# A dynamic 3x3 convolution on eight cores: the output product as three float32r products of high and low parts

## The chip, the cores and the metric

The kernel runs on one Trainium2 chip, on all 8 cores. Each core takes four of the 32 images, and no core waits for another. The time is the device time of the slowest core in microseconds. One core has five engines with a queue of instructions each: TensorE (PE in the profile, with PEld for its weight loads), VectorE (DVE), ScalarE (ACT), GpSimd (POOL) and SyncE (SP, which here only starts transfers). They are tied together by semaphores alone. In this kernel everything an engine does stands in one queue, written out by hand, and is taken in that order.

## The reference

For each image of 256 channels and 48x48 pixels the input is normalised in 32 groups, projected to 64 channels (`f`), convolved with a 3x3 kernel whose weights are computed from the image itself, projected back to 256 channels and added to the input. Cut to what matters:

```python
f = relu(einsum('oc,nchw->nohw', Wc, x) + bc)            # 1x1, 256 -> 64
gk1 = relu(mean(x, axis=(2, 3)) @ Wc.T + bc)
g_kern = (gk1[:, :, None] * Wkk + bkk).reshape(N, Cm, 3, 3)
xm = x.reshape(N, C, 3, 16, 3, 16).max(axis=(3, 5))
sk = relu(einsum('oc,nckl->nokl', Wc, xm) + bc)
dynW = relu(einsum('oj,ncjkl->nockl', Wck, stack([g_kern, sk], 2)) + bck)
y = vmap(conv_one)(f, dynW) + b_ad                        # 3x3, 64 -> 64, weights per image
out = einsum('oc,nchw->nohw', Wf, y) + bf                 # 1x1, 64 -> 256
return x + out                                            # x here is the raw input
```

In the reference the convolution's `x` is the group-normalised one.

## The kernel before, in words

An image is cut into an upper and a lower half of 24 rows, which lie on lanes 0 to 63 and 64 to 127, and into three chunks `c` of 8 rows each per half, 384 pixels. The 256 channels are two halves `t` of 128. `n` is the image, 0 to 3, and `LAST` is 3. The steps for an image are:

- statistics of the input: ACT sums (L410) and sums squares (L419) over a channel half, 2304 pixels each; DVE does this for two of the eight halves (L604). PE joins them in groups (`group_means`, `group_squares`), DVE makes the normalised weights `wcn_t` (`normalise`).
- maxima of the nine blocks: DVE, `outer_maxima` (L620) and `middle_maxima` (L626). PE projects them (`project_features`, L812), DVE adds the bias (`pooled_features`, L652, sets `relu_ready`), and the convolution's weights follow: on DVE for the images 0 and 1, on POOL for the images 2 and 3 (`weight_sums`, L370 and L373, then `weights_low`, L386), with ACT between them (`weights_high`, `weights_full`).
- the projection `project` (L839) in fp32 into three banks of PSUM. ACT takes it out twice (`f_high` as f16, `f_full` as f32), DVE or POOL subtract for `f_lo`. SP copies both to `even_stack` and `odd_stack` by four transfers (`stack`), which PE awaits with `stacked`.
- the convolution of chunk `c`, `conv(n, c)`: `conv_first`, nine f16 products of 128x128 (L876), and `conv_second`, twelve of 128x64 in pairs (L888), all in one bank of PSUM. `conv_ready` (L857 to L861) lets it begin when the bank's last reader is done.
- `y_out(n, c)` on ACT (L495) takes the bank out as `Y` in f32 and sets `y_ready`.
- `unit(n, c, t)`: PE multiplies `Y` by the output weights in f32 (L916), one product for each half of the lanes. DVE adds bias and input in place (L689, two instructions a unit) and sets `result`; SP stores. Units alternate between two pairs of banks, and PE waits for `result` of the unit before in the same pair. One pair (`F_PAIR`) is also part of the projection's banks.

There are 12 chunks and 24 units on a core. What decides the order of the work is the order of the calls at the end of each engine's function. On PE the units of image n-1 stand between the convolutions of image n: `units(n-1, 0)`, `conv(n, 0)`, `units(n-1, 1)`, `project(n+1)`, `conv(n, 1)`, `group_means(n+2)`, `units(n-1, 2)`, `conv(n, 2)`, `group_squares(n+2)`. For n = 1 the units of chunk 0 are split. `group_means(n)` waits among others for `relu_ready` of n, that is, for `pooled_features(n-1)`. On ACT the order for n = 1 is `own_stats(3, 0)` (both sums of a channel half), `y_out(1, 0)`, `bias(2)`, `own_mean(3, 1)`, `f_high(2)`, `f_full(2)`, `own_variance(3, 1)`, `y_out(1, 1)`, `spread_square(3)`, `weights_high(2)`, `weights_full(2)`, `y_out(1, 2)`.

Of the kernel before, what the change touches and what calls it, by code (L numbers as in the profile page):

```python
# [44 lines left out]
P = 128  # L45
HALVES = 2
# [3 lines left out]
CM = 64  # L50
# [63 lines left out]
def build(nc, x, consts, out):  # L114
    N = x.shape[0]
    ctx = ExitStack()
    with ctx:
        def sb(name, shape, dt=F32):
            return ctx.enter_context(nc.sbuf_tensor(name, shape, dt))
# [49 lines left out]
        odd_stack = sb("odd_stack", [P, N, FROWS, PITCH], F16)  # L169
        Y = sb("Y", [P, N, HPIX])  # L170
        ps = ctx.enter_context(nc.psum_tensor("ps", [P, 8, BANK], F32))
# [46 lines left out]
        conv_mm = sem("conv_mm")  # L218
        y_ready = sem("y_ready")
        out_mm = sem("out_mm")  # L220
        result = sem("result")
# [107 lines left out]
        def _(pool):  # L329
# [27 lines left out]
            def output_weights():  # L357

                pool.wait_ge(bias_mm, 1)
                nc.gpsimd.tensor_scalar(wft[:], wft[:], bnd[:, 5:6], bnd[:, 13:14], ALU.mult, ALU.mult) \  # L360
                    .then_inc(out_weights, 1)

# [35 lines left out]
        def _(act):  # L398
# [93 lines left out]
            def y_out(n, c):  # L492

                act.wait_ge(conv_mm, CHUNKS * n + c + 1)
                nc.scalar.activation(Y[:, n, CPIX * c:CPIX * (c + 1)], ps[:, conv_bank(n, c), 0:CPIX],  # L495
                                     ACT.Identity).then_inc(y_ready, 1)
# [49 lines left out]
        def _(dve):  # L546
# [127 lines left out]
            def f_low(n):  # L674
# [4 lines left out]
                    .then_inc(f_lo_ready, 1)  # L679

            def unit(n, c, t):

# [40 lines left out]
            middle_maxima(2, 0)  # L723
            f_low(1)
            weights_low(1)
            unit(0, 0, 0)
            middle_maxima(2, 1)
            outer_maxima(2, 0)
            unit(0, 0, 1)
            normalise(2)  # L730
            units(0, 1)
            outer_maxima(2, 1)
            for n in range(1, N):
                if n > 1:
                    units(n - 1, 0)
                    if n < LAST:
                        for t in range(HALVES):
                            outer_maxima(n + 1, t)
                    units(n - 1, 1)
                if n < LAST:  # L740
                    gain_part(n + 1)
                    pooled_features(n + 1)
                units(n - 1, 2)
                if n + 2 < N:
                    for t in range(HALVES):
                        middle_maxima(n + 2, t)
                    normalise(n + 2)
            for c in range(CHUNKS):
                units(LAST, c)

        @block.tensor
        def _(pe):
# [104 lines left out]
            def conv_ready(n, c):  # L857

                pe.wait_ge(f_hi_ready, n + 1)
                if n > 0:  # L860
                    pe.wait_ge(y_ready, CHUNKS * n + c - 1)  # L861

# [35 lines left out]
            def unit(n, c, t):  # L898


                pe.wait_ge(out_weights, 1)
                pe.wait_ge(bias_known, HALVES)
# [6 lines left out]
                if before:  # L909
                    pe.wait_ge(result, made[before])  # L910
                elif bank == OUT_BANK:

                    pe.wait_ge(y_ready, CHUNKS)
                for q in range(PAR):
                    lanes = slice(CM * q, CM * (q + 1))
                    nc.tensor.matmul(ps[:, bank + q, 0:CPIX], wft[lanes, t, :],  # L916
                                     Y[lanes, n, CPIX * c:CPIX * (c + 1)], start=True, stop=True).then_inc(out_mm, 1)
                units_done[0] += 1
# [100 lines left out]
```

## Time and profile before

| | |
|---|---|
| three runs, us | 118.59, 118.66, 117.89 |
| median, us | 118.59 |
| span of the profiled execution, slowest core (core 5), us | 116.3 |
| spans of its eight cores, us | 106.6 to 116.3 |
| PE busy | 102.3 us, 88% of the span |
| DVE busy | 73.2 us, 63% |
| ACT busy | 54.7 us, 47% |
| POOL busy | 23.7 us, 20% |

The span goes from the first to the last instruction of a core. The page gives no device time of its own for the profiled execution; the median of the timed runs is 2.3 us above its span, and the working below adds this to a span. The busy time is a union: products that run side by side count once. The cores 4 to 7 form the second die.

### The profile page before, as it was taken

The page shows a single profiled execution, that of the slowest core. Times are in us where ns is not written, and L with a number is a line of the kernel's source. Part 1 is how long each engine was busy: PE and PEld are TensorE (multiplying, and loading weights), DVE is VectorE, ACT ScalarE, POOL GpSimd, SP SyncE. Part 2 cuts the span into 40 slices and gives each one's busy share as a digit, 9 for nine tenths or more (in the row PEclk, how much of TensorE's full clock was granted, in tenths as well). Part 3 has the DMA queues.
Part 4 walks back from the last instruction along what each step waited for, and adds up shares of the span by engine and source line. Part 5 has one row for each costly group of instructions (what it writes and reads, how often), then busy time and mean ns, then how long its engine had stood idle before and what let it go on. Part 6 is the DMA issues. An engine that isn't in the chain of part 4 may idle for free.

```text
span 116.3 us, 1738 instructions; the slowest of 8 cores (106.6 to 116.3 us)
## 1 busy us (share of the span) xinstructions
PE 102.3 (88%) x644; PEld 50.1 (43%) x644; DVE 73.2 (63%) x129; ACT 54.7 (47%) x96; POOL 23.7 (20%) x28
## 2 busy tenths in 40 slices
PE   0799169999998999999999999989999999979940
PEld 0445033455544764454535445426544444334410
DVE  0670878787959998989700969990042707396190
ACT  5005949979939669049999830110861010100100
POOL 8119900001000000000089140003874000000000
PEclk9999955898888888888888888888888888888885
DMA  5999999982398965406604460706137451619545
GB/s 120 178 279 299 348 352 330 336 311 69 102 187 190 285 247 125 114 0 271 269 7 119 119 271 0 276 3 267 27 92 234 155 228 49 271 64 395 217 188 218
DMA packets 6183, 22.12 MB, mean 190 GB/s; under 512 B 672, under 2 KB 928, under 8 KB 5280
## 3 DMA queue, kind: packets, MB, share of 16 engines
q1 hardware_dynamic: 6176, 22.02, 59.2%
q8 instruction: 5, 0.08, 0.3%
q14 instruction: 2, 0.02, 0.0%
HBM read 9.81 MB, written 9.44 MB: 166 GB/s over the span
## 4 chain that ended last, share of the span: by engine, by line
PE 71%; DVE 11%; DMA 10%; issue 2%; ACT 1%; SPq 1%; DVEq 1%
PE ps L876 18%; PE ps L916 16%; PE ps L888 13%; PE ps L839 13%; DMA X<-x 10%; DVE X L689 7%; PE ps L768 5%; PE ps L812 3%; DVE feats L620 1%; DVE strips L604 1%; PE ps L797 1%; PE ps L788 1%; PE ps L832 1%; ACT shares L441 1%; PE ps L799 1%
## 5 line engine op out<-in xcount | busy, mean ns | idle before, releaser
L689 DVE SCALAR_TENSOR_TENSOR X<-ps,out_bias,X 128x384 f32<-128x384 f32 x48 | 26.4, 609 | 23.7 <-PE ps L916 23.7
L916 PE MATMUL ps<-Y,const 64*128 64x384 f32 x96 | 23.3, 600 | 1.4 <-DVE X L689 1.4
L839 PE MATMUL ps<-X,wcn_t 128*64 128x384 f32 x96 | 21.4, 565 | 0.5 <-DVE X L689 0.5
L495 ACT ACTIVATE Y<-ps 128x384 f32<-128x384 f32 x12 | 5.9, 489 | 27.3 <-PE ps L888 27.2
L410 ACT ACTIVATE unused<-X 128x2304 bf16<-128x2304 f32 x6 | 12.7, 2114 | 7.9 <-DMA X<-x 7.9
L620 DVE TENSOR_REDUCE feats<-X 128x6 f32<-128x1536 f32 x8 | 13.8, 1737 | 0.0
L916 PEld LDWEIGHTS ps<-Y,const 64*128 64x128 f32 x96 | 9.3, 215 | 10.4 <-issue 10.4
L768 PE MATMUL ps<-f_hi 128*32 128x448 f16 x48 | 13.5, 441 | 0.0
L419 ACT ACTIVATE unused<-X,shift 128x2304 bf16<-128x2304 f32 x6 | 13.3, 2215 | 0.1
L839 PEld LDWEIGHTS ps<-X,wcn_t 128*64 128x64 f32 x96 | 8.9, 155 | 6.8 <-issue 4.9
L370 POOL TENSOR_TENSOR dyn_b<-const,pooled 128x768 f32<-128x768 f32 x2 | 3.0, 1490 | 42.8 <-DVE pooled L652 42.8
L888 PE MATMUL ps<-even_stack,dyn_hi 128*64 128x384 f16 x36 | 9.4, 375 | 0.0
L888 PE MATMUL ps<-odd_stack,dyn_hi 128*64 128x384 f16 x36 | 9.3, 375 | 0.0
L888 PE MATMUL ps<-even_stack,dyn_lo 128*64 128x384 f16 x36 | 9.2, 370 | 0.0
L888 PE MATMUL ps<-odd_stack,dyn_lo 128*64 128x384 f16 x36 | 9.2, 370 | 0.0
L876 PE MATMUL ps<-f_lo,dyn_hi 128*128 128x384 f16 x36 | 9.0, 370 | 0.0
L876 PE MATMUL ps<-f_hi,dyn_lo 128*128 128x384 f16 x36 | 8.8, 370 | 0.0
L876 PE MATMUL ps<-f_hi,dyn_hi 128*128 128x384 f16 x36 | 8.8, 369 | 0.0
L604 DVE BATCH_NORM_STATS2 strips<-X 128x6 f32<-128x384 f32 x12 | 5.9, 547 | 3.7 <-DMA X<-x 3.7
L470 ACT ACTIVATE f_hi<-ps,f_bias 128x1152 f16<-128x1152 f32 x4 | 4.9, 1221 | 6.5 <-PE ps L839 6.5
L768 PEld LDWEIGHTS ps<-f_hi 128*32 128x32 f16 x48 | 5.1, 114 | 6.5 <-issue 3.8
L626 DVE TENSOR_REDUCE feats<-X 128x3 f32<-128x768 f32 x8 | 7.4, 943 | 0.0
(91 smaller groups left out, 114.7 us busy)
## 6 DMA issues: line engine op xcount, KB each, us to landing
X<-x SPq DMA_DIRECT2D x7, 1152.0 KB, 13.7
out<-X SPq DMA_DIRECT2D x9, 768.0 KB, 3.9
out<-X SPq DMA_DIRECT2D x6, 384.0 KB, 3.0
X<-x SPq DMA_DIRECT2D x2, 576.0 KB, 10.7
even_stack<-f_hi SPq DMA_DIRECT2D x4, 169.0 KB, 2.7
odd_stack<-f_hi SPq DMA_DIRECT2D x4, 169.0 KB, 2.8
even_stack<-f_lo SPq DMA_DIRECT2D x4, 169.0 KB, 2.6
odd_stack<-f_lo SPq DMA_DIRECT2D x4, 169.0 KB, 2.8
```

The costliest lines, as they stand in the source:

```text
L410: nc.scalar.activation(unused[:], X[:, n, t, :], ACT.Identity, scale=1.0 / PIX, accum_out=feats[:, n, t, MEAN:MEAN + 1]).then_inc(act_mean, 1)
L419: nc.scalar.activation(unused[:], X[:, n, t, :], ACT.Square, scale=1.0 / SIDE, bias=shift[:, n, t:t + 1], accum_out=feats[:, n, t, VAR:VAR ...
L495: nc.scalar.activation(Y[:, n, CPIX * c:CPIX * (c + 1)], ps[:, conv_bank(n, c), 0:CPIX], ACT.Identity).then_inc(y_ready, 1)
L604: nc.vector.bn_stats(strips[:, n, k, :], X[:, n, 1, STRIP * k:STRIP * (k + 1)]) \
L620: nc.vector.tensor_reduce(found[:, 0:K:K - 1], blocks[:, 0:K:K - 1], AX.XY, ALU.max).then_inc(maxima, 1)
L626: nc.vector.tensor_reduce(found[:, 1], blocks[:, 1], AX.XY, ALU.max).then_inc(maxima, 1)
L689: ins = nc.vector.scalar_tensor_tensor(out=rows, in0=ps[:, bank + q, 0:CPIX].rearrange("p (r w) -> p r w", w=SIDE), scalar=out_bias[:, t:t ...
L768: nc.tensor.matmul(ps[0:CM // 2, 1, 0:BANK - CM], zeros, f_hi[:, LAST, 0:1, 0:CM // 2].to_broadcast([P, (BANK - CM) // (CM // 2), CM // 2] ...
L839: mm = nc.tensor.matmul(ps[CM * h:CM * (h + 1), F_BANK + c, 0:CPIX], wcn_t[:, n, t, :], rows_of(n, t, c)[:, h], start=(t == 0), stop=(t == ...
L876: nc.tensor.matmul(ps[:, conv_bank(n, c), 0:CPIX], w[:, n, kx, 0:2, :].rearrange("p s o -> p (s o)"), f[:, n, r:r + CROWS, kx:kx + SIDE], ...
L888: mm = nc.tensor.matmul(ps[rows, conv_bank(n, c), 0:CPIX], w[:, n, kx, slot, :], f[:, n, r + CROWS * c:r + CROWS * (c + 1), kx:kx + SIDE], ...
L916: nc.tensor.matmul(ps[:, bank + q, 0:CPIX], wft[lanes, t, :], Y[lanes, n, CPIX * c:CPIX * (c + 1)], start=True, stop=True).then_inc(out_mm, 1)
```

## The change

`Y`, one f32 tensor for all images, is replaced by `y_hi` and `y_lo`, two float32r tensors with room for two images each. ACT writes `y_hi` from PSUM. DVE gets a new step `y_low(n, c)`, which subtracts `y_hi` from the same bank of PSUM. POOL splits the output weights in the same way into `w_hi` and `w_lo`, two more instructions in the preparation. A unit on PE is now six float32r products in place of two f32 ones: high weights by high part, low weights by high part, high weights by low part, all added up in PSUM. The third kind waits for `y_lo_ready`. `conv_ready` waits for `y_lo_ready` where it waited for `y_ready`. The calls on DVE get twelve `y_low` at places written out by hand. The calls on PE and ACT stand in the same order as before.

```diff
-        Y = sb("Y", [P, N, HPIX])
+        y_hi = sb("y_hi", [P, 2, HPIX], F32R)
+        y_lo = sb("y_lo", [P, 2, HPIX], F32R)
+        w_hi = sb("w_hi", [P, HALVES, P], F32R)
+        w_lo = sb("w_lo", [P, HALVES, P], F32R)
...
                 nc.gpsimd.tensor_scalar(wft[:], wft[:], bnd[:, 5:6], bnd[:, 13:14], ALU.mult, ALU.mult) \
+                    .then_inc(scale_step, 1)
+                pool.wait_ge(scale_step, 4)
+                nc.gpsimd.tensor_copy(w_hi[:], wft[:]).then_inc(out_weights, 1)
+                pool.wait_ge(out_weights, 1)
+                nc.gpsimd.tensor_tensor(w_lo[:], wft[:], w_hi[:].bitcast(F32), ALU.subtract) \
                     .then_inc(out_weights, 1)
...
+            def y_low(n, c):
+
+                at = slice(CPIX * c, CPIX * (c + 1))
+                dve.wait_ge(y_ready, CHUNKS * n + c + 1)
+                nc.vector.tensor_tensor(y_lo[:, n % 2, at], ps[:, conv_bank(n, c), 0:CPIX], y_hi[:, n % 2, at].bitcast(F32),
+                                        ALU.subtract).then_inc(y_lo_ready, 1)
...
             f_low(1)
+            y_low(0, 0)
             weights_low(1)
+            y_low(0, 1)
             unit(0, 0, 0)
+            y_low(0, 2)
             middle_maxima(2, 1)
             outer_maxima(2, 0)
             unit(0, 0, 1)
             normalise(2)
+            y_low(1, 0)
             units(0, 1)
             outer_maxima(2, 1)
+            y_low(1, 1)
             for n in range(1, N):
                 if n > 1:
                     units(n - 1, 0)
+                    y_low(n, 0)
                     if n < LAST:
                         for t in range(HALVES):
                             outer_maxima(n + 1, t)
                     units(n - 1, 1)
+                    y_low(n, 1)
                 if n < LAST:
                     gain_part(n + 1)
                     pooled_features(n + 1)
                 units(n - 1, 2)
+                if n == LAST:
+                    units(n, 0)
+                    unit(n, 1, 0)
+                y_low(n, 2)
                 if n + 2 < N:
                     for t in range(HALVES):
                         middle_maxima(n + 2, t)
                     normalise(n + 2)
-            for c in range(CHUNKS):
-                units(LAST, c)
+            unit(LAST, 1, 1)
+            units(LAST, 2)
...
                 if n > 0:
-                    pe.wait_ge(y_ready, CHUNKS * n + c - 1)
+                    pe.wait_ge(y_lo_ready, CHUNKS * n + c - 1)
...
-                for q in range(PAR):
-                    lanes = slice(CM * q, CM * (q + 1))
-                    nc.tensor.matmul(ps[:, bank + q, 0:CPIX], wft[lanes, t, :],
-                                     Y[lanes, n, CPIX * c:CPIX * (c + 1)], start=True, stop=True).then_inc(out_mm, 1)
+                for k, (w, y) in enumerate(((w_hi, y_hi), (w_lo, y_hi), (w_hi, y_lo))):
+                    if y is y_lo:
+                        pe.wait_ge(y_lo_ready, CHUNKS * n + c + 1)
+                    for q in range(PAR):
+                        lanes = slice(CM * q, CM * (q + 1))
+                        mm = nc.tensor.matmul(ps[:, bank + q, 0:CPIX], w[lanes, t, :],
+                                              y[lanes, n % 2, CPIX * c:CPIX * (c + 1)],
+                                              start=(k == 0), stop=(k == 2))
+                        if k == 2:
+                            mm.then_inc(out_mm, 1)
```

On three places the order of instructions says more than the diff. The first is VectorE around the convolution of image 1, from the last step of `normalise(2)` (L646) to `pooled_features(2)` (L652). Before:

```order
L646 TENSOR_SCALAR wcn_t<-const,norm 128x128 [waits norm_step]
L689 SCALAR_TENSOR_TENSOR X<-ps,out_bias,X 128x8x48 [waits out_mm,bias_known]
L689 SCALAR_TENSOR_TENSOR X<-ps,out_bias,X 128x8x48 [waits out_mm]
L689 SCALAR_TENSOR_TENSOR X<-ps,out_bias,X 128x8x48 [waits out_mm,bias_known]
L689 SCALAR_TENSOR_TENSOR X<-ps,out_bias,X 128x8x48 [waits out_mm]
L620 TENSOR_REDUCE feats<-X 128x2x3 [waits loaded_2_1]
L659 SCALAR_TENSOR_TENSOR dyn_a<-per_gain,gain,beside 128x768 [waits gain_tables,gain_ready]
L652 TENSOR_SCALAR pooled<-ps,f_bias 128x12 [waits bias_ready,feats_mm]
```

The same place now; every line number is that of the changed kernel:

```order
L656 TENSOR_SCALAR wcn_t<-const,norm 128x128 [waits norm_step]
L695 TENSOR_TENSOR y_lo<-ps,y_hi 128x384 [waits y_ready]
L706 SCALAR_TENSOR_TENSOR X<-ps,out_bias,X 128x8x48 [waits out_mm,bias_known]
L706 SCALAR_TENSOR_TENSOR X<-ps,out_bias,X 128x8x48 [waits out_mm]
L706 SCALAR_TENSOR_TENSOR X<-ps,out_bias,X 128x8x48 [waits out_mm,bias_known]
L706 SCALAR_TENSOR_TENSOR X<-ps,out_bias,X 128x8x48 [waits out_mm]
L630 TENSOR_REDUCE feats<-X 128x2x3 [waits loaded_2_1]
L695 TENSOR_TENSOR y_lo<-ps,y_hi 128x384 [waits y_ready]
L669 SCALAR_TENSOR_TENSOR dyn_a<-per_gain,gain,beside 128x768 [waits gain_tables,gain_ready]
L662 TENSOR_SCALAR pooled<-ps,f_bias 128x12 [waits bias_ready,feats_mm]
```

`y_low(1, 0)` stands ahead of the results of the units (0, 1), and `y_low(1, 1)` ahead of `gain_part(2)` and `pooled_features(2)`. The second place is VectorE one image later, from `outer_maxima(3, 0)` (L620) to `pooled_features(3)`. Before:

```order
L620 TENSOR_REDUCE feats<-X 128x2x3 [waits loaded_3_0]
L620 TENSOR_REDUCE feats<-X 128x2x3 [waits loaded_3_1]
L689 SCALAR_TENSOR_TENSOR X<-ps,out_bias,X 128x8x48 [waits out_mm,bias_known]
L689 SCALAR_TENSOR_TENSOR X<-ps,out_bias,X 128x8x48 [waits out_mm]
L689 SCALAR_TENSOR_TENSOR X<-ps,out_bias,X 128x8x48 [waits out_mm,bias_known]
L689 SCALAR_TENSOR_TENSOR X<-ps,out_bias,X 128x8x48 [waits out_mm]
L659 SCALAR_TENSOR_TENSOR dyn_a<-per_gain,gain,beside 128x768 [waits gain_tables,gain_ready]
L652 TENSOR_SCALAR pooled<-ps,f_bias 128x12 [waits bias_ready,feats_mm]
```

And now:

```order
L695 TENSOR_TENSOR y_lo<-ps,y_hi 128x384 [waits y_ready]
L630 TENSOR_REDUCE feats<-X 128x2x3 [waits loaded_3_0]
L630 TENSOR_REDUCE feats<-X 128x2x3 [waits loaded_3_1]
L706 SCALAR_TENSOR_TENSOR X<-ps,out_bias,X 128x8x48 [waits out_mm,bias_known]
L706 SCALAR_TENSOR_TENSOR X<-ps,out_bias,X 128x8x48 [waits out_mm]
L706 SCALAR_TENSOR_TENSOR X<-ps,out_bias,X 128x8x48 [waits out_mm,bias_known]
L706 SCALAR_TENSOR_TENSOR X<-ps,out_bias,X 128x8x48 [waits out_mm]
L695 TENSOR_TENSOR y_lo<-ps,y_hi 128x384 [waits y_ready]
L669 SCALAR_TENSOR_TENSOR dyn_a<-per_gain,gain,beside 128x768 [waits gain_tables,gain_ready]
L662 TENSOR_SCALAR pooled<-ps,f_bias 128x12 [waits bias_ready,feats_mm]
```

Here `y_low(2, 0)` came ahead of the two maxima of image 3 and `y_low(2, 1)` ahead of `gain_part(3)` and `pooled_features(3)`. The third place is TensorE at the unit (0, 0, 0) and the start of `conv(1, 0)`. Before:

```order
L916 MATMUL ps<-Y,const 128x384 [waits y_ready,f32_ready,bias_known,out_weights]
L916 MATMUL ps<-Y,const 128x384
L876 MATMUL ps<-f_hi,dyn_hi 128x384 [waits dyn_hi_ready,y_ready,f_hi_ready]
```

And now, where the unit has the numbers L947 and the convolution L904:

```order
L947 MATMUL ps<-y_hi,w_hi 128x384 [waits y_ready,f32_ready,bias_known,out_weights]
L947 MATMUL ps<-y_hi,w_hi 128x384
L947 MATMUL ps<-y_hi,w_lo 128x384 x2
L947 MATMUL ps<-y_lo,w_hi 128x384 [waits y_lo_ready]
L947 MATMUL ps<-y_lo,w_hi 128x384
L904 MATMUL ps<-f_hi,dyn_hi 128x384 [waits dyn_hi_ready,y_lo_ready,f_hi_ready]
```

The unit grew from two products to six, and both its end and the convolution behind it wait for VectorE.

## Rows read from the trace of the kernel before

**Rows 1.** Cores: span, mean granted TensorE clock; the dies' medians.

```profile
core 5: 116.3 us, clock 0.816
die 0 (median of its cores): 107.8 us, clock 0.972
die 1 (median of its cores): 115.7 us, clock 0.833
```

**Rows 2.** Costliest groups: busy us, mean ns of one, idle before them.

```profile
L689 DVE SCALAR_TENSOR_TENSOR X<-ps,out_bias,X 128x384 f32<-128x384 f32 x48 | 26.4, 609 | 23.7 <-PE ps L916 23.7
L916 PE MATMUL ps<-Y,const 64*128 64x384 f32 x96 | 23.3, 600 | 1.4 <-DVE X L689 1.4
...
L620 DVE TENSOR_REDUCE feats<-X 128x6 f32<-128x1536 f32 x8 | 13.8, 1737 | 0.0
```

**Rows 3.** Chain that ended last, core 5: start, us, engine, tile, line.

```profile
46.49 1.88 PE ps L876 x9
...
54.88 1.67 DVE feats L620
...
56.68 0.77 PE ps L812 x13
...
62.47 0.23 PE ps L788 x4
...
71.75 1.31 PE ps L888 x12
...
77.36 1.81 PE ps L839 x8
...
84.75 1.80 PE ps L916 x8
...
93.42 1.31 PE ps L888 x12
```

**Rows 4.** Timeline of core 5, 43 to 57 us: start, us.

```profile
43.98 1.36 DVE L678 TENSOR_TENSOR f_lo<-f,f_hi 128x1152 f16<-128x1152 f32 x1
...
45.26 0.95 DVE L631 SCALAR_TENSOR_TENSOR dyn_lo<-dyn_a,dyn_hi 128x768 f16<-128x768 f32 x1
...
46.42 0.77 PE L876 MATMUL ps<-f_hi,dyn_hi 128*128 128x384 f16 x3
...
51.60 2.11 ACT L410 ACTIVATE unused<-X 128x2304 bf16<-128x2304 f32 x1
...
52.69 2.19 DVE L689 SCALAR_TENSOR_TENSOR X<-ps,out_bias,X 128x384 f32<-128x384 f32 x4
...
54.79 1.74 DVE L620 TENSOR_REDUCE feats<-X 128x6 f32<-128x1536 f32 x1
...
56.29 0.47 ACT L495 ACTIVATE Y<-ps 128x384 f32<-128x384 f32 x1
```

**Rows 5.** Timeline of core 5, 57 to 65 us.

```profile
57.23 1.02 DVE L659 SCALAR_TENSOR_TENSOR dyn_a<-per_gain,gain,beside 128x768 f32<-128x768 f32 x1 [0.70 <-ACT gain L459]
...
58.17 0.23 DVE L652 TENSOR_SCALAR pooled<-ps,f_bias 128x12 f32<-128x12 f32 x1
58.48 1.49 POOL L370 TENSOR_TENSOR dyn_b<-const,pooled 128x768 f32<-128x768 f32 x1 [30.73 <-DVE pooled L652]
...
60.05 1.81 POOL L373 TENSOR_TENSOR dyn_a<-dyn_a,dyn_b 128x768 f32<-128x768 f32 x1
...
61.84 2.23 POOL L379 TENSOR_TENSOR f_lo<-f,f_hi 128x1152 f16<-128x1152 f32 x1
...
63.85 0.48 ACT L495 ACTIVATE Y<-ps 128x384 f32<-128x384 f32 x1
```

**Rows 6.** Transfers of the page: KB each, us from issue to landing.

```profile
odd_stack<-f_lo SPq DMA_DIRECT2D x4, 169.0 KB, 2.8
```

**Rows 7.** Stretches of core 5: busy us of each engine, granted clock.

```profile
12.00:15.40 3.40, 0.03 (x3) 0.05 (x2) 3.16 (x8) 2.80 (x5) 2.46 (x2) 0.87 1.02 351
15.40:21.00 5.60, 5.31 (x31) 2.67 (x33) 4.49 (x8) 4.32 (x11) 0.00 (x0) 0.50 1.02 339
```

More of the change, by code:

```diff
@@ L39 @@
 F16 = mybir.dt.float16
+F32R = mybir.dt.float32r
 BF16 = mybir.dt.bfloat16
@@ L219, in build @@
         y_ready = sem("y_ready")
+        y_lo_ready = sem("y_lo_ready")
         out_mm = sem("out_mm")
@@ L494, in y_out @@
                 act.wait_ge(conv_mm, CHUNKS * n + c + 1)
-                nc.scalar.activation(Y[:, n, CPIX * c:CPIX * (c + 1)], ps[:, conv_bank(n, c), 0:CPIX],
+                nc.scalar.activation(y_hi[:, n % 2, CPIX * c:CPIX * (c + 1)], ps[:, conv_bank(n, c), 0:CPIX],
                                      ACT.Identity).then_inc(y_ready, 1)
@@ L898, in unit @@
             def unit(n, c, t):
-                pe.wait_ge(out_weights, 1)
+                pe.wait_ge(out_weights, 2)
                 pe.wait_ge(bias_known, HALVES)
@@ L911, in unit @@
                 elif bank == OUT_BANK:
-                    pe.wait_ge(y_ready, CHUNKS)
-                for q in range(PAR):
-                    lanes = slice(CM * q, CM * (q + 1))
-                    nc.tensor.matmul(ps[:, bank + q, 0:CPIX], wft[lanes, t, :],
-                                     Y[lanes, n, CPIX * c:CPIX * (c + 1)], start=True, stop=True).then_inc(out_mm, 1)
+                    pe.wait_ge(y_lo_ready, CHUNKS)
+                for k, (w, y) in enumerate(((w_hi, y_hi), (w_lo, y_hi), (w_hi, y_lo))):
[8 more added lines that the diff above has]
+                            mm.then_inc(out_mm, 1)
                 units_done[0] += 1
```

## The prediction

> **What bounds the kernel now.** I read the cores first. Core 5 is the slowest, and its die shows a granted clock of 0.83 where the other shows 0.97 [rows 1], so every price below is one of core 5, taken at its own clock. The table of busy time has PE at 88%, and the chain of waits agrees: it runs through PE's products for most of its length, with short pieces of DVE in it [rows 3]. The groups show DVE's results (L689) idle for 23.7 us while they wait for PE's products (L916), and those waiting 1.4 us for DVE [rows 2]. So TensorE's queue sets the time, and a product saved is time saved, as long as nothing else comes late. The second reading is by order. One piece of the chain is already DVE's: `outer_maxima(2, 1)` ends at 56.55, and `project_features(2)` starts behind it at 56.68 [rows 3]. There DVE has no slack at all, and what is put into its queue ahead of that instruction counts.
>
> **The products.** A unit costs 1.80 / 2 = 0.90 us (two units, x8 [rows 3]). The 48 products of the code are recorded as 96 [rows 2], so a unit is four records, side by side in two pairs. Single-pass f16 products of the same 384 pixels take 1.88 / 9 = 0.21 each [rows 3]; a unit of before is thus four such times, one of now three if float32r is single-pass, 0.63. No row shows a float32r product. Its bounds are one pass (0.21) and half of the f32 price (two passes, 0.42, a unit of 1.26); I take one pass, the nearest row in width, and round the gain of a unit down to 0.25 for the first product's exposed weight load. Over 24 units that is 6.0 us, if all lie on the path.
>
> **The additions in the preparation.** POOL's two instructions on 128x256 are far smaller than L370's 1.49 us on 128x768 [rows 5]; the weights are needed first at 45 us, and POOL has no other work ahead of 58.48. They cost nothing.
>
> **The additions on DVE.** Twelve `y_low` read 384 pixels from PSUM. L689 does that with one more operand in 0.61 [rows 2], the f_lo subtraction (L678) 1152 pixels in 1.36, 0.45 by thirds [rows 4]. I take 0.56. That is 6.7 us for an engine with over 40 us idle; the sum of it is harmless. What is queued behind each is not. DVE takes its instructions in order, so a `y_low` that waits for a convolution and for ACT's `y_out` holds up all that stands behind it. I walk along these places, with PE's gain put in where it falls.
>
> **Place one, conv(1, 0).** It used to wait for `y_out(0, 1)`, now for `y_low(0, 1)`. On DVE f_lo starts at 43.98 and dyn_lo at 45.26 [rows 4]; with two `y_low` around dyn_lo the second ends at 45.26 + 0.5 + 0.95 + 0.5 = 47.2. The convolution started at 46.42 [rows 4]: +0.8, less 0.25 for the next unit. PE's `group_squares(2)`, and behind it ACT's statistics of image 3 (L410 at 51.60), come +0.6.
>
> **Place two, y_low(1, 0).** ACT reaches `y_out(1, 0)` only behind `own_stats(3, 0)`, at 56.29 [rows 4], now 56.9; it ends at 57.35. Nobody needed it early before. Now DVE, which began the results of units(0, 1) at 52.69 [rows 4], stands until 57.4, subtracts to 57.9, does four results (2.1) to 60.0 and `outer_maxima(2, 1)` (1.74) to 61.75. Before, that ended at 56.55: **+5.2**, and PE stands for it, since `project(2)` needs these results for its bank and these maxima.
>
> **Place three, y_low(1, 1) ahead of pooled_features(2).** `project(2)` and all that hangs on it moves by 5.2, with ACT's chain f_high, f_full, own_variance, `y_out(1, 1)`: from 63.85 [rows 5] to 69.05, done 69.55. DVE then does `y_low(1, 1)` to 70.1, `gain_part(2)` (0.95) and `pooled_features(2)` (0.23) to 71.3. Before, this stood at 58.17 [rows 5], some 4 us ahead of its need. Now `group_means(3)` on PE, which waits for it and ran at 62.47 [rows 3], runs at 71.35: **+8.9**. From there to the second half of `conv(2, 0)` PE took 71.75 - 62.47 = 9.3 [rows 3], now 8.3 with four cheaper units, to 79.65. But POOL only starts at 71.35: 1.49, 1.81 and 2.23 [rows 5] with a gap give f_lo at 77.0, and two issues of 0.5 and a landing of 2.8 [rows 6] give the stacks at 80.3. So 80.3 against 71.75: **+8.5**.
>
> **Place four, y_low(2, 0) ahead of the maxima of image 3.** `conv(2, 0)` ends at 81.6; `y_out` 0.5, `y_low` 0.56, two maxima 3.4, four results 2.2 give 88.3. Before, `project(3)` got its bank at 77.36 [rows 3]: **+11.0**.
>
> **Place five, y_low(2, 1) ahead of pooled_features(3).** From the bank to the end of `conv(2, 1)` PE took 84.75 - 77.36 = 7.4 [rows 3], so 95.7. `y_out` 0.5, `y_low` 0.56, gain and pooled 1.2 give 98.0; POOL's three 5.6 give 103.7; the stacks 3.3 more, 107.0. PE needed them at 95.7 + 8.67 - 1.0 = 103.4. The second half of `conv(3, 0)` began at 93.42 [rows 3]: **+13.6**.
>
> **The end.** From 93.42 to the end of the span were 22.9 us. Two units save 0.5. The others take turns with DVE's results there, and `y_out` plus `y_low` (1.1) stand where DVE waited for a product anyway, since on PE a unit of 0.9 to 1.1 lies there; I count nothing. 107.0 + 22.9 - 0.5 = 129.4, with the 2.3 outside the span 131.7.
>
> **The clock.** PE now stands still four times for 3 us or more: ahead of the results and of the maxima of place two, ahead of `group_means(3)`, ahead of `project(3)`'s bank and ahead of `conv(3, 0)`. The trace shows one such stretch, 12.0 to 15.4 with PE 0.03 busy, and behind it 5.6 us at a granted clock of 0.50, which is 1.2 GHz [rows 7]. Work at 0.50 that would run at 0.81 loses 38% of its time, up to 2.1 us in such a stretch. Behind the first two stands waits of other engines cover part of it, and products that wait for DVE lose nothing. From none to four stretches this is 0 to 8.6 us; I take 3. The sum is 134.7, **forecast 135**.
>
> The Trainium skill (TensorE: Matmul & The Clock Gate, "HAM oscillation — how this bites in real kernels") tells of a kernel in which every wait between bursts of products sent the array to half clock, and charges each burst behind it. The one stretch here agrees. By that rule all four count in full, and the sum would be 131.7 + 8.6 = 140.3; I keep 3, since two of the four have a wait behind them that absorbs it.
>
> **Rivals.**
> (1) **The waits are hidden, the products pay: faster.** If DVE found each `y_hi` ready when it came to it, PE would gain its 6.0: 112.6. For it speaks that DVE is only 63% busy and waits 23.7 us for PE [rows 2]. Against it stands one row: `y_out(1, 0)` at 56.29, where DVE arrives at 52.69 [rows 4]. It decides from the point where ACT did that step before its statistics. 4%. A net nothing, with half of it hidden, 3%.
> (2) **float32r costs two passes.** A unit of 1.26 in place of 0.63; some 12 of the 24 units lie where PE is the one waited for, +7.5: 142. No row excludes it. 8%.
> (3) **Only the first detour counts.** If `pooled_features` late by 13 and 18 us were absorbed by slack, +5.2 +0.6 and two thirds of the gain: 118.6 + 5.8 - 4 + 3 = 123 to 127. Against it: the weights of image 2 had about 4 us of slack, less than the shift. 7%.
> (4) **The slow die gets its clock back.** With PE idle for long stretches the 0.81 might go; die 0 does the same work in 107.8 against 115.7 [rows 1], 7.9 less. Perhaps two thirds of it would remain, as waits on DVE, ACT and POOL don't shrink: 130. 8%. The Trainium skill (TensorE: Matmul & The Clock Gate, "Seeing it yourself") speaks of a peak-current limit over a die, held while the load of dense products lasts; the rows show 0.81 on core 5 up to the last units, and whether four stands end that load no run here shows.
>
> **How the numbers follow.** The forecast has 70%, with an own range of 129 to 141: at the low end no cold clock and a `y_low` of 0.45, at the high end the cold clock in full. Rival 4 lies within it, rivals 1 and 3 below, rival 2 above. 128 to 142 leaves out the 14% of rivals 1 and 3 and half of rival 2, some 2 in 10. A measurement can tell about 1% here. Faster 0.04, same 0.03, slower 0.93.
>
> **What would show each step.** In the profile of the changed kernel: the float32r products of a unit in 0.6 to 0.7 (two passes: 1.26). On DVE an idle stretch ahead of the third to fifth group of `y_low` (L695), put down to ACT's `y_hi` (L505), the longest some 4 to 8 us. `outer_maxima(2, 1)` at 60 and not at 54.8; `pooled_features(2)` at 71 and not at 58. PE idle ahead of `group_means(3)` for some 3.8 us, and ahead of `conv(3, 0)`. A granted clock of 0.5 in stretches of the middle. The forecast is wrong if ACT reaches `y_out(1, 0)` early, if DVE doesn't stand at these places, or if the products take another number of passes.

## The result and the profile after

The changed kernel takes 136.42 us (median of 4 runs, 136.25 to 137.77) against 118.4 us (4 runs, 117.89 to 118.66). The ratio is 1.1606, with a 95% interval of 1.1329 to 1.1882: slower by about a sixth. The forecast was 135, in a range of 128 to 142.

The profiled execution took 137.77 us. Its rows here are of core 6, except where core 2 is named. First the cores: span and mean granted clock.

```profile
core 5: 132.3 us, clock 0.880
core 6: 135.5 us, clock 0.772
core 7: 132.3 us, clock 0.777
```

Against [rows 1] the slow core is not the story: the fastest of the eight has 131.4 us, 15 more than the slowest of before. Core 5 at a clock of 0.88 has the same span as core 7 at 0.78 and is 3 us ahead of core 6 at 0.77. Time follows PE's clock less closely than in the kernel before, where the two dies were 7.9 us apart, so something else sets most of it. The list of waits says what (line, waited for, total us, times, longest):

```profile
DVE y_lo L695 <- ACT y_hi L505: 36.7, 8, 9.3
ACT y_hi L505 <- PE ps L916: 25.2, 6, 8.1
...
PE ps L867 <- DVE X L706: 6.4, 2, 3.5
...
PE ps L816 <- DVE pooled L662: 3.6, 1, 3.6
...
PE ps L947 <- DVE X L706: 2.2, 5, 0.9
PE ps L904 <- POOL dyn_lo L396: 2.1, 1, 2.1
```

In [rows 2] DVE's idle time stood ahead of its results L689 and cost nothing. Now it stands ahead of `y_low` (L695), 36.7 us, with other work queued behind it; and PE, which hardly waited, waits for DVE at `project` (L867), at `group_means` (L816) and for POOL's weights. The costs of the new work in the groups of the page, which is that of core 2 with a span of 135.4 us (busy, mean ns of one, idle before):

```profile
L695 DVE TENSOR_TENSOR y_lo<-ps,y_hi 128x384 fp32r<-128x384 f32 x12 | 6.6, 554 | 38.5 <-ACT y_hi L505 38.5
L706 DVE SCALAR_TENSOR_TENSOR X<-ps,out_bias,X 128x384 f32<-128x384 f32 x48 | 26.4, 608 | 2.3 <-PE ps L947 2.2
...
L947 PE MATMUL ps<-y_hi,w_hi 64*128 64x384 f32 x48 | 11.4, 465 | 2.2 <-DVE X L706 2.2
...
L947 PE MATMUL ps<-y_lo,w_hi 64*128 64x384 f32 x48 | 9.6, 386 | 0.0
L947 PE MATMUL ps<-y_hi,w_lo 64*128 64x384 f32 x48 | 9.5, 383 | 0.0
```

A `y_low` is 0.55 us, as taken. Each float32r product is one record of one pass (48 for 24 units and two lane halves, where f32 had 96), so the change does what it says. The timeline of PE puts the pairs 0.20 us apart:

```profile
98.54 0.48 PE L947 MATMUL ps<-y_hi,w_hi 64*128 64x384 f32 x2
98.86 0.36 PE L947 MATMUL ps<-y_hi,w_lo 64*128 64x384 f32 x2
99.06 0.36 PE L947 MATMUL ps<-y_lo,w_hi 64*128 64x384 f32 x2
99.25 0.36 PE L947 MATMUL ps<-y_hi,w_hi 64*128 64x384 f32 x2
...
99.94 0.76 PE L904 MATMUL ps<-f_hi,dyn_hi 128*128 128x384 f16 x3
```

Two units take 99.94 - 98.54 = 1.40 us, against 1.80 in [rows 3]: 0.20 less a unit. Where the time went is read from DVE's timeline, whose rows answer to those of L689, L620, L659 and L652 in [rows 4, 5]:

```profile
57.96 0.56 DVE L695 TENSOR_TENSOR y_lo<-ps,y_hi 128x384 fp32r<-128x384 f32 x1 [4.01 <-ACT y_hi L505]
58.44 2.18 DVE L706 SCALAR_TENSOR_TENSOR X<-ps,out_bias,X 128x384 f32<-128x384 f32 x4
60.54 1.75 DVE L630 TENSOR_REDUCE feats<-X 128x6 f32<-128x1536 f32 x1
70.16 0.56 DVE L695 TENSOR_TENSOR y_lo<-ps,y_hi 128x384 fp32r<-128x384 f32 x1 [7.88 <-ACT y_hi L505]
70.63 1.01 DVE L669 SCALAR_TENSOR_TENSOR dyn_a<-per_gain,gain,beside 128x768 f32<-128x768 f32 x1
71.56 0.22 DVE L662 TENSOR_SCALAR pooled<-ps,f_bias 128x12 f32<-128x12 f32 x1
...
78.66 0.56 DVE L695 TENSOR_TENSOR y_lo<-ps,y_hi 128x384 fp32r<-128x384 f32 x1 [3.32 <-ACT y_hi L505]
79.14 1.80 DVE L636 TENSOR_REDUCE feats<-X 128x3 f32<-128x768 f32 x2
...
81.80 2.19 DVE L706 SCALAR_TENSOR_TENSOR X<-ps,out_bias,X 128x384 f32<-128x384 f32 x4
83.91 0.55 DVE L695 TENSOR_TENSOR y_lo<-ps,y_hi 128x384 fp32r<-128x384 f32 x1
84.37 3.40 DVE L630 TENSOR_REDUCE feats<-X 128x6 f32<-128x1536 f32 x2
87.69 2.18 DVE L706 SCALAR_TENSOR_TENSOR X<-ps,out_bias,X 128x384 f32<-128x384 f32 x4
99.18 0.56 DVE L695 TENSOR_TENSOR y_lo<-ps,y_hi 128x384 fp32r<-128x384 f32 x1 [9.31 <-ACT y_hi L505]
...
100.58 0.23 DVE L662 TENSOR_SCALAR pooled<-ps,f_bias 128x12 f32<-128x12 f32 x1
```

DVE stands 4.0, 7.9 and 9.3 us at three `y_low` with steps behind them that PE or POOL need; the maxima of image 2 end 5.8 us later than before, `pooled_features(2)` comes at 71.56 and not at 58.17, `pooled_features(3)` at 100.58. What PE's long stands do to its clock is seen by stretches (busy PE, PEld, DVE, ACT, POOL, then the granted clock, the share of the DMA engines and GB/s). The last row is the middle of the kernel before, on its core 5:

```profile
56.30:59.50 3.20, 0.00 (x0) 0.00 (x0) 1.54 (x4) 3.17 (x6) 0.00 (x0) 0.81 0.00 0
59.50:62.90 3.40, 3.28 (x14) 1.27 (x15) 2.78 (x4) 1.18 (x3) 0.00 (x0) 0.50 0.30 122
...
73.10:76.50 3.40, 3.40 (x15) 1.46 (x11) 2.19 (x4) 1.22 (x2) 3.32 (x3) 0.50 0.00 0
...
90.20:93.60 3.40, 3.40 (x25) 1.90 (x22) 0.00 (x0) 0.00 (x0) 0.00 (x0) 0.50 0.59 231
...
107.30:114.00 6.70, 5.88 (x28) 3.39 (x30) 2.53 (x6) 0.49 (x1) 0.76 (x1) 0.50 0.83 286
...
50.00:76.00 26.00, 25.81 (x185) 12.79 (x183) 18.22 (x32) 16.51 (x30) 7.15 (x4) 0.81 0.42 149
```

The stands ahead of these stretches were 3.5, 3.6 and 2.9 us, and for the fourth 0.7 and 2.1 us with three products between them. Behind each PE works at 1.2 GHz, 17 us in all, where [rows 7] showed one such stretch in the preparation and the middle of the kernel before had none. At 0.50 in place of 0.81, 17 us of work lose up to 38%, 6.5 us.

### The profile page after: what moved, and what is told of

Same layout as the page of the kernel before. It is cut to its first block, busy times and chain, and to the rows that moved or that the text cites. A ratio compares the mean times of both kernels' runs of the same rounds, so it can differ in the third digit from the quotient of the medians.

```text
span 135.4 us, 1848 instructions; the slowest of 8 cores (131.4 to 135.5 us)
## 1 busy us (share of the span) xinstructions
PE 107.3 (79%) x692; PEld 57.8 (43%) x692; DVE 79.0 (58%) x141; ACT 54.9 (41%) x96; POOL 25.3 (19%) x30
## 4 chain that ended last, share of the span: by engine, by line
issue 50%; PE 18%; POOL 10%; DMA 8%; DVE 7%; POOLq 2%; ACT 1%; SPq 1%; DVEq 0%
DMA X<-x 8%; PE ps L904 5%; DVE X L706 4%; PE ps L916 3%; PE ps L867 3%; POOL dyn_a L383 3%; PE ps L796 3%; POOL f_lo L389 2%; POOL dyn_b L380 2%; DVE strips L614 2%; PE ps L947 2%; POOLq L118 2%; POOL dyn_lo L396 1%; POOL w_lo L370 1%; ACT y_hi L505 1%
## 5 line engine op out<-in xcount | busy, mean ns | idle before, releaser
L867 PE MATMUL ps<-X,wcn_t 128*64 128x384 f32 x96 | 24.6, 627 | 6.4 <-DVE X L706 6.4
L695 DVE TENSOR_TENSOR y_lo<-ps,y_hi 128x384 fp32r<-128x384 f32 x12 | 6.6, 554 | 38.5 <-ACT y_hi L505 38.5
L505 ACT ACTIVATE y_hi<-ps 128x384 fp32r<-128x384 f32 x12 | 5.8, 487 | 26.2 <-PE ps L916 26.2
L867 PEld LDWEIGHTS ps<-X,wcn_t 128*64 128x64 f32 x96 | 9.7, 167 | 13.6 <-DVE X L706 8.0
L947 PE MATMUL ps<-y_hi,w_hi 64*128 64x384 f32 x48 | 11.4, 465 | 2.2 <-DVE X L706 2.2
L904 PE MATMUL ps<-f_hi,dyn_lo 128*128 128x384 f16 x36 | 10.4, 421 | 2.1 <-POOL dyn_lo L396 2.1
L904 PE MATMUL ps<-f_hi,dyn_hi 128*128 128x384 f16 x36 | 9.9, 406 | 1.6 <-issue 0.9
L904 PE MATMUL ps<-f_lo,dyn_hi 128*128 128x384 f16 x36 | 10.3, 412 | 0.0
L947 PE MATMUL ps<-y_lo,w_hi 64*128 64x384 f32 x48 | 9.6, 386 | 0.0
L947 PE MATMUL ps<-y_hi,w_lo 64*128 64x384 f32 x48 | 9.5, 383 | 0.0
L947 PEld LDWEIGHTS ps<-y_hi,w_hi 64*128 64x128 f32 x48 | 5.5, 215 | 7.4 <-issue 7.3
```

The source lines that it names most:

```text
L505: nc.scalar.activation(y_hi[:, n % 2, CPIX * c:CPIX * (c + 1)], ps[:, conv_bank(n, c), 0:CPIX], ACT.Identity).then_inc(y_ready, 1)
L695: nc.vector.tensor_tensor(y_lo[:, n % 2, at], ps[:, conv_bank(n, c), 0:CPIX], y_hi[:, n % 2, at].bitcast(F32), ALU.subtract).then_inc(y_lo ...
L867: mm = nc.tensor.matmul(ps[CM * h:CM * (h + 1), F_BANK + c, 0:CPIX], wcn_t[:, n, t, :], rows_of(n, t, c)[:, h], start=(t == 0), stop=(t == ...
L904: nc.tensor.matmul(ps[:, conv_bank(n, c), 0:CPIX], w[:, n, kx, 0:2, :].rearrange("p s o -> p (s o)"), f[:, n, r:r + CROWS, kx:kx + SIDE], ...
L947: mm = nc.tensor.matmul(ps[:, bank + q, 0:CPIX], w[lanes, t, :], y[lanes, n % 2, CPIX * c:CPIX * (c + 1)], start=(k == 0), stop=(k == 2))
```

## The experiments

Where a text below says by how much a run is faster than the changed kernel, it is the difference of two medians that were not taken side by side. The kernel before took 118.4 us beside the changed kernel and 117.69 beside place2, pooled, order and f32, so up to 0.7 us of such a difference can come from that. The theory is that of the prediction: what costs is the work queued on VectorE behind a `y_low` that waits, plus the cold clock behind PE's stands. Against it stand the added work itself, wherever it is placed, and the products.

**place2** moves one call.

```diff
             normalise(2)
-            y_low(1, 0)
             units(0, 1)
             outer_maxima(2, 1)
+            y_low(1, 0)
             y_low(1, 1)
```

> One edit to the changed kernel: y_low(1, 0) stands behind outer_maxima(2, 1) in VectorE's queue, not ahead of the results of units(0, 1). Nothing else moves. Theory (instructions queued behind a waiting y_low): the 5.2 us of place two go; what place three to five add stays, and one of the four cold stretches goes with it, so 136.4 - 5 to 6 = 130 to 131.5; pooled_features(2) at 66 to 68 and not at 71.6. Rival A (the change is slow by the added work on VectorE and the longer chains of small products, wherever they stand): no change, 135 to 137. Rival B (the cold clock is most of it): 133 or less of a gain, as three cold stretches stay.

Measured: 131.1 us (5 runs, 129.58 to 131.82), kernel before 117.69 on the same chip; ratio 1.1109 (1.1067 to 1.1152). That is 5.3 us less than the changed kernel (4.6 if each is taken against the kernel before that ran beside it) for one instruction that stands elsewhere. The `y_low` now waits 0.25 us and not 4.0. `pooled_features(2)` came at 64.48 on core 6. That profile was already 2.5 us ahead of the changed kernel's at the last step of `normalise(2)`, before the place of the edit (51.14 and 53.60), so the step lies where it was expected, at 66.9 on the other's time. Rival A is refuted.

**pooled** moves the other kind.

```diff
                     units(n - 1, 1)
-                    y_low(n, 1)
                 if n < LAST:
                     gain_part(n + 1)
                     pooled_features(n + 1)
+                y_low(n, 1)
                 units(n - 1, 2)
```

with the `y_low(1, 1)` ahead of the loop left out.

> One edit to the changed kernel: y_low(n, 1) stands behind gain_part(n + 1) and pooled_features(n + 1), for n = 1, 2, 3. y_low(1, 0) stays ahead of the results of units(0, 1). Theory: places three and five go (3.3 + 2.6 us of the walk) and the two cold stretches with them, some 9 to 11 us: 125 to 127.5, with place two's 5 us still there. pooled_features(2) at about 63.5, pooled_features(3) at 88 to 89. Rival A (added work, wherever it stands): 135 to 137. Rival B (only ACT's late y_out(1, 0) counts, and pooled_features has slack): 134 to 136.

Measured: 126.56 us (4 runs, 125.96 to 126.66). 9.9 us less (9.2 with each against the kernel before beside it). Its DVE, core 6:

```profile
57.34 0.56 DVE L695 TENSOR_TENSOR y_lo<-ps,y_hi 128x384 fp32r<-128x384 f32 x1 [4.01 <-ACT y_hi L505]
59.91 1.74 DVE L630 TENSOR_REDUCE feats<-X 128x6 f32<-128x1536 f32 x1
63.29 0.23 DVE L662 TENSOR_SCALAR pooled<-ps,f_bias 128x12 f32<-128x12 f32 x1 [0.71 <-PE ps L839]
70.88 0.56 DVE L695 TENSOR_TENSOR y_lo<-ps,y_hi 128x384 fp32r<-128x384 f32 x1 [7.36 <-ACT y_hi L505]
```

The wait of 7.4 us is still there, hardly shorter, and now costs nothing: `pooled_features(2)` is past, and no step of PE waits for what is behind it. The stand of place two, 4.0 us, is untouched. A wait is dear by what is behind it, not by its length.

**order** makes both moves and puts `y_low(n, 0)` behind the `outer_maxima` of image n + 1.

> The three moves together: y_low(1, 0) behind outer_maxima(2, 1), y_low(n, 1) behind pooled_features(n + 1), y_low(n, 0) behind outer_maxima(n + 1). All products and all twelve subtractions stay. Theory: most of the 18 us go; what stays is the 0.8 us of conv(1, 0), and y_low work of 0.5 each ahead of results and maxima at project(3), against the cheaper units: 118 to 122. Rival A: 135 to 137. Rival B (the products save nothing and cost a clock or power price of their own): above 124.

Measured: 121.5 us (6 runs, 121.02 to 122.5), before 117.69; ratio 1.0307 (1.027 to 1.0345). 14.9 of the 18 us are gone (14.2 with each against the kernel before beside it) with all of the new work still done. Most of the remaining 3.6 to 3.8 lie at `project(3)`: PE waits 2.9 us, where it waited 0.5 in the kernel before, for the results of units(1, 1), which stand behind two maxima of 3.4 us on DVE. Behind this stand the granted clock is 0.55 from 80 to 84 us.

**max** makes that third move alone.

```diff
                     units(n - 1, 0)
-                    y_low(n, 0)
                     if n < LAST:
                         for t in range(HALVES):
                             outer_maxima(n + 1, t)
+                    y_low(n, 0)
```

> One edit to the changed kernel: y_low(n, 0) stands behind the two outer_maxima of image n + 1, for n = 2 (and 3, where there are none). Place four of the walk alone. The walk booked +2.5 us for it, as y_low(2, 0) waits for conv(2, 0) ahead of the maxima. But the profile after shows VectorE busy without a break from 78.66 to 89.8 there, with y_low(2, 0) at 83.91 waiting for nothing: its units(1, 0) results came late already, because y_low(1, 2) had waited 3.3 us ahead of middle_maxima(3) and normalise(3). Theory as put in the walk: 133.5 to 134.5. Corrected theory (the stand is at y_low(1, 2), and moving y_low(2, 0) only swaps work of equal length): 135.5 to 137, no change.

Measured: 136.88 us (6 runs, 135.27 to 137.79), where the changed kernel had 136.42: nothing, as the corrected theory says. `y_low(2, 0)` waits for nobody in either. DVE comes to it late because `y_low(1, 2)` had held up two maxima, the normalisation and the results of units(1, 0), as its unbroken rows from 78.66 on show above. But it is late by little. The `y_hi` that it needs is written by this row of the changed kernel:

```profile
83.10 0.49 ACT L505 ACTIVATE y_hi<-ps 128x384 fp32r<-128x384 f32 x1 [3.99 <-PE ps L916]
```

It ends at 83.59, and `y_low(2, 0)` starts at 83.91. So two things hold the maxima of image 3, the backlog and the wait, and they end 0.3 us apart; taking away either alone should gain next to nothing. For `y_low(2, 0)` this run shows it; no run moved `y_low(1, 2)` alone.

**f32** keeps order and subtractions, and goes back to the f32 product. A unit still waits for `y_lo_ready`, now ahead of its first product.

```diff
-                for k, (w, y) in enumerate(((w_hi, y_hi), (w_lo, y_hi), (w_hi, y_lo))):
...
+                pe.wait_ge(y_lo_ready, CHUNKS * n + c + 1)
+                for q in range(PAR):
+                    lanes = slice(CM * q, CM * (q + 1))
+                    nc.tensor.matmul(ps[:, bank + q, 0:CPIX], wft[lanes, t, :],
+                                     y_hi[lanes, n % 2, CPIX * c:CPIX * (c + 1)], start=True, stop=True).then_inc(out_mm, 1)
```

> The changed kernel with its order, its twelve y_low and its waits as they are, but with the output product of before: two f32 products a unit from the unsplit weights, where y_hi holds the whole y in f32. y_low still computes, on a difference of zero, and its result is not used in a product; the unit waits for it ahead of its first product. Theory: the order is what costs, so this is as slow as the changed kernel, plus the 0.2 to 0.25 us a unit that the three passes saved where PE is waited for: 137 to 140. Rival A (the float32r products and their six short instructions are what costs): back near 118 to 124.

Measured: 137.24 us (4 runs, 135.9 to 138.47); ratio 1.1604 (1.1519 to 1.169). The loss is there without a single float32r product. The cheaper products give this kernel 0.8 us of their 4.8 (1.5 with each against the kernel before beside it), a difference within the spread of the runs, since PE is not what is waited for.

**prod** is the opposite: the products alone. VectorE's queue and the waits are those of before, no `y_low` runs, and the third kind multiplies `y_hi` by the high weights a second time, so that its output holds nearly twice the product.

```diff
...
-                for k, (w, y) in enumerate(((w_hi, y_hi), (w_lo, y_hi), (w_hi, y_lo))):
+                for k, (w, y) in enumerate(((w_hi, y_hi), (w_lo, y_hi), (w_hi, y_hi))):
```

> The products alone: VectorE's queue and every wait as in the kernel before, no y_low at all; a unit is six float32r products, and the third kind multiplies y_hi once more instead of y_lo. The correction by the low part of y is left out. Theory: PE gains 0.2 us a unit, but only where it is the one waited for; at project(3)'s bank and at the last units it takes turns with VectorE, so of 4.7 us some 1.5 to 3 arrive: 115.5 to 117. Rival A (the full gain arrives): 113.5. Rival B (the products cost something else, such as the clock): 118 or more.

Measured: 116.55 us (8 runs, 116.06 to 117.5) against 118.37 (17 runs, 117.75 to 118.85), 1.8 less, and no run of either overlaps. So even with no subtraction less than half of 24 x 0.20 arrives. Its waits show where a part of the rest stays, turns with DVE's results that PE now reaches sooner:

```profile
PE ps L934 <- DVE X L706: 1.8, 4, 0.8
...
PE ps L856 <- DVE X L706: 1.3, 1, 1.3
```

The first are the units, the second is the projection. In the kernel before these two waits were 1.4 and 0.5 us, so they take 1.2 of the 3.0 us that did not arrive. Where the other 1.8 stay is open.

**warm** is the changed kernel with products on zeros in PE's stands, into the bank of the next convolution. `filler` issues these products, and FILL is (22, 24, 32).

```diff
+                    if n > 1 and c == 1:
+                        pe.wait_ge(y_lo_ready, CHUNKS * (n - 1))
+                        filler(FILL[0], conv_bank(n - 1, 1))
...
+                    pe.wait_ge(y_lo_ready, CHUNKS * n + 1)
+                    filler(FILL[1], conv_bank(n, 2))
                     group_means(n + 2)
...
+                    if n == LAST:
+                        conv_ready(n, 0)
+                        filler(FILL[2], conv_bank(n, 0))
                     conv(n, 0)
```

> The changed kernel with products on zeros (32 columns of weights, 256 of zeros) put into PE's long stands: 22 ahead of the bank wait of project(2) and project(3), 24 ahead of group_means(3), 32 ahead of conv(3, 0), sized to end before the awaited step. Nothing waits less. Theory: the waits stay and only the cold clock goes; the prediction had 3 us for it, the sum of the walk without it being 131.7: 131 to 133.5, with a granted clock that does not fall to 0.5 in the middle. Rival A (the cold clock costs nothing, as the work behind the stands has slack): 136. Rival B (it is most of the loss): below 128.

Measured: 131.84 us (4 runs, 131.54 to 132.56); ratio 1.1166 (1.1052 to 1.128). DVE waits nearly as long for `y_hi` (33.4 us, 36.7 in the changed kernel), but the clock never falls in the middle, as the stretches of its core 7 show:

```profile
56.00:62.00 6.00, 4.91 (x32) 2.82 (x30) 4.01 (x6) 4.67 (x8) 0.00 (x0) 0.81 0.05 15
...
90.00:96.00 6.00, 6.00 (x49) 3.21 (x45) 0.00 (x0) 2.33 (x2) 0.00 (x0) 0.81 0.43 148
98.00:112.00 14.00, 14.00 (x102) 8.97 (x101) 6.90 (x15) 2.44 (x4) 7.09 (x4) 0.81 0.40 138
```

The cold clock was thus worth 4.6 us, and more by what the last filler cost, which was too long: in the chain it takes 4.31 us to 106.39, and `conv(3, 0)` starts only then, though POOL's last weights for it were ready at 105.54.

```profile
103.89 1.65 POOL L397 TENSOR_TENSOR dyn_lo<-dyn_b,dyn_hi 128x768 f16<-128x768 f32 x1
```

And the chain:

```profile
102.09 4.31 PE ps L805 x32
106.39 1.88 PE ps L916 x9
108.28 1.31 PE ps L928 x12
```

The second half, here at 108.2, also needs the copies of `f_lo`; the last was issued at 104.48 and takes 2.8 us to land, so it could not have begun before 107.3. The filler cost at most 0.9 us, and the cold clock 4.6 to 5.5. It is a quarter to a third of the 18 us and not most of them, which refutes rival B.

**best** keeps the change and mends the queue: `y_low(1, 0)` and `y_low(n, 1)` stand as in order, the four maxima of image 3 directly behind `pooled_features(2)`, and `middle_maxima(2, 0)` behind `unit(0, 0, 0)`. The part that is new against order:

```diff
                 if n < LAST:
                     gain_part(n + 1)
                     pooled_features(n + 1)
+                if n + 2 < N:
+                    for t in range(HALVES):
+                        middle_maxima(n + 2, t)
+                        outer_maxima(n + 2, t)
+                y_low(n, 1)
                 units(n - 1, 2)
```

> All twelve y_low and all float32r products, with VectorE's queue in another order: the three moves of the run named order, and in addition the four maxima of image 3 directly behind pooled_features(2), where VectorE stood idle for 5 us in the kernel before, and middle_maxima(2, 0) behind unit(0, 0, 0). Theory: project(3) no longer waits for the results behind the maxima, 114 to 118. Rival (the twelve subtractions eat what the products give): 118.4, no change.

Measured: 116.93 us (6 runs, 116.43 to 117.89) against 118.37; ratio 0.9889 (0.9799 to 0.9978). Faster than the kernel before by 1.1%, a small gain: the upper end of the interval is 0.2% below no change.

**bmax** is the kernel before with the maxima of image 3 moved in the same way and nothing of the change.

> A control without the change: the kernel before, where only the four maxima of image 3 move directly behind pooled_features(2) in VectorE's queue. Theory: project(3) is freed from a stand of 0.5 us on the slow core and of more on a core at full clock: 115.5 to 117.5. If it is as fast as the run named best, the change itself gives nothing even in a good order. Rival: no change, 118.

Measured: 117.55 us (median of 14 runs; all but one between 116.36 and 118.29) against 118.37. The one left out took 108.43, with a mean granted clock of 0.955 or more on every core. The move alone is worth 0.8. It leaves 0.6 us between this and best, too little for the spread of the runs: that the change itself gives something in a good order is not shown for the slowest core's time. The spans of single cores say more. Those with a mean clock below 0.85 took 113.9 us in best and 115.2 in bmax (medians of 27 and 63), those above 0.92 took 107.4 and 105.9 (of 20 and 48). So best, with the change, is 1.3 us faster than bmax where TensorE's clock is low and 1.5 us slower where it is high. That VectorE's subtractions are what counts at the high clock is likely, and no run shows it.

**best4** is best with `f_low(1)` moved from VectorE to GpSimd.

> The kernel of the run named best, and the subtraction f_low(1) moved from VectorE to GpSimd, which is idle then; 1.4 us less in VectorE's queue between 44 and 46 us, 2.2 us on GpSimd. y_low(0, 0) and y_low(0, 1) start that much earlier, and conv(1, 0), which waited for y_low(0, 1), no longer stands. Theory: 0.5 to 0.8 us less than best, 116 to 116.5. Rival (the stack transfers of image 1, which follow f_low(1), come late and take it back): 117 or more.

Measured: 117.37 us (median of 6 runs; all but one between 117.13 and 118.49) against 118.6 on its chip, no better than best. The one left out, with every core's mean clock at 0.93 or more, took 111.27, and the profile is of that one. The rival's number is right and its reason is not. The rows of core 0:

```profile
42.08 2.25 POOL L389 TENSOR_TENSOR f_lo<-f,f_hi 128x1152 f16<-128x1152 f32 x1 [12.31 <-ACT f L490]
...
43.15 1.99 DVE L642 SCALAR_TENSOR_TENSOR dyn_lo<-dyn_a,dyn_hi 128x768 f16<-128x768 f32 x1 [0.18 <-ACT dyn_hi L496]
45.06 0.55 DVE L696 TENSOR_TENSOR y_lo<-ps,y_hi 128x384 fp32r<-128x384 f32 x1
...
45.71 0.66 PE L902 MATMUL ps<-f_hi,dyn_hi 128*128 128x384 f16 x3 [2.06 <-issue]
```

`dyn_lo` took 1.99 us beside GpSimd's subtraction, 0.95 without it [rows 4]. That gives back 1.04 of the 1.36 us, and `conv(1, 0)` still waits for the `y_low` behind it, which ends at 45.61. Behind this stand of 2.1 us the granted clock was 0.57 from 46 to 50 us.

## Why the prediction was right, and where its steps were not

The forecast of 135 missed 136.42 by 1%, and the mechanism is shown: the moves place2, pooled and order take out 5.3, 9.9 and 14.9 us and leave the work as it is. That the number is so close is in part luck, as two errors below partly cancel. Step by step, with the walk on core 5 of before and the profile on core 6 of after, which is already 0.6 us later at `f_low(1)`, ahead of every `y_low` (44.54 and 43.98):

| step | walk | measured |
|---|---|---|
| `y_out(1, 0)` starts | 56.9 | 57.46 |
| maxima of image 2 end | 61.75 | 62.3 |
| `pooled_features(2)` done | 71.3 | 71.8 |
| second half of `conv(2, 0)` | 80.3 | 81.7 |
| results of units(1, 1) done | 88.3 | 89.9 |
| `pooled_features(3)` done | 98.0 | 100.8 |
| second half of `conv(3, 0)` | 107.0 | 110.2 |
| end of the span | 129.4 | 135.5 |

- **The products.** Right in kind (single-pass); the gain of a unit was booked as 0.25 and is 0.20. That most of it would come in where DVE is late was not in the walk but in f32 and prod: 0.8 and 1.8 us arrive of 4.8.
- **The preparation.** "They cost nothing" holds for PE, but was too simple for DVE. `w_lo` takes 1.31 us, not far less than 1.49. It runs beside DVE's dyn_lo and ends 0.6 us behind it, and DVE's f_lo of image 0, which starts before it ends, took 1.74 us and not 1.36:

```profile
28.86 1.31 POOL L370 TENSOR_TENSOR w_lo<-const,w_hi 128x256 fp32r<-128x256 f32 x1
```

```profile
28.55 1.05 DVE L641 SCALAR_TENSOR_TENSOR dyn_lo<-dyn_a,dyn_hi 128x768 f16<-128x768 f32 x1 [0.57 <-ACT dyn_hi L495]
29.66 1.74 DVE L688 TENSOR_TENSOR f_lo<-f,f_hi 128x1152 f16<-128x1152 f32 x1
```

  It reached no one: PE's f16 products follow each other there as before.
- **Places one, two, three.** Right to 0.6 us each up to `pooled_features(2)`, nearly all of it the later start; place2 and pooled take away what they were said to hold. Behind it, the second half of `conv(2, 0)` was said to wait for the stacks at 80.3. It came at 81.7 and waited for nobody: PE itself reached it later, behind the stretch at a clock of 0.50 from 73.1 to 76.5. **Place five** is right as well: `pooled` took its stand away, and the wait of PE for `dyn_lo` with it.
- **Place four** is the step that failed. "y_low(2, 0) ahead of the maxima of image 3" was given +2.5 (from +8.5 to +11.0), and the move in max changes nothing. The delay exists (results at 89.9), but `y_low(2, 0)` does not hold it alone: `y_low(1, 2)`, one place earlier, with a wait of 3.3 us, had made DVE late, and the walk had computed this backlog nowhere. The number came out by luck, because the backlog and the wait end within 0.3 us of each other.
- **The clock.** The term was mis-sized: 3 against 4.6 to 5.5. The walk without it gave 131.7, and warm, without a cold clock, 131.84, with up to 0.9 of an overlong filler in it; so the walk without the clock was up to 0.8 too long, and this covers a part of what the clock was too short. The end of the span in particular, 22.4 us after the second half of `conv(3, 0)` in the walk, took 25.3 with a clock of 0.50 up to 114 and 21.7 in warm. The rule of the Trainium skill (TensorE: Matmul & The Clock Gate, "HAM oscillation — how this bites in real kernels") is that each stand is charged to the burst behind it, and the trace agrees: all four bursts are cold. They cost 4.6 to 5.5 us of the 6.5 that they can at most, so discounting two of them was wrong. But the prediction's 8.6 for that rule was further off than its 3, since it took all four bursts as 5.6 us long, as in [rows 7], and three of them were 3.4.
- **The rivals.** Faster at hidden waits: refuted by the time, and by DVE's wait of 4.0 us for `y_out(1, 0)`, the row that this rival hung on. Two passes: refuted by the records, which lie 0.20 us apart. Only the first detour counts: refuted by pooled, with 9.9 us from the others. The slow die's clock: it was not given back. In the profiled execution six cores had 0.81 between the cold stretches to the end, and cores 4 and 5 had 1.0 from 56 us on. The price of 5 us was about right: over the four runs the cores with a mean clock of 0.90 or more took 127.4 to 129.1 us, those below 0.80 took 131.4 to 135.5. But in every run at least four cores were of the second kind, and the slowest of them is the time.

## What to carry to other kernels

An instruction that waits costs what is queued behind it, not what it takes: twelve subtractions of 0.55 us on an engine that was idle for a third of the time cost 15 us at the wrong places, and at others the kernel with them was 3.6 us slower or 1.4 faster than the kernel before. Before work is put into an in-order queue, list for each new wait the time at which its releaser really runs (here ACT's own queue made it 5.6 us later than PE's) and the first instruction behind it that somebody is waiting for; if the engine reaches it earlier, put it behind that instruction. Add to every stand of TensorE as long as these (2.1 us in best4, 2.9 to 3.6 here) the half clock of the burst behind it, and expect only as much of a cheaper product as the engine that takes it out leaves.

## What the runs showed of the hardware that was not expected

- A float32r product of 64x384 on one half of the lanes runs at the f16 rate, 0.20 us a pass at a clock of 0.81, and beside its twin on the other half. Its weight load of 64x128 took 0.22 us and stayed hidden behind the passes, except ahead of the first pair behind a convolution, where the next pair came 0.32 us later and not 0.20.
- VectorE is slowed by GpSimd on f32 operands in SBUF: DVE's 128x768 scalar_tensor_tensor took 1.99 us beside GpSimd's 2.25 us subtraction, the same within 0.01 on cores 0, 2, 4 and 6, and 0.95 alone. GpSimd's subtraction, which had started first, hardly changed (2.25 against 2.23). On core 0 the two overlapped for 1.18 us and DVE lost 1.04, so it got almost nothing done in that time.
- Four stands of PE, three of 2.9 to 3.6 us and one of 0.7 and 2.1, were followed on core 6 by 3.4 to 6.7 us at a granted clock of 0.50. On each of the other seven cores the mean clock also fell around all four, and short products on zeros in the stands prevented it on all eight up to 112 us.
- A kernel in which every core waits on DVE depends less on PE's clock: in the changed kernel a mean clock above 0.90 against one below 0.80 made some 5 us of 133, where in the kernel before 0.97 against 0.83 made 7.9 of 116.
